# Local layers of a transformer block: new sequences on all engines, ScalarE squares from the projection's bank

**Profile.** The page is one execution under the profiler, slowest core; times in us unless marked ns, Lnnn a source line. Parts: engine busy times, 40 slices in busy tenths (PEclk is TensorE's granted clock), DMA queues, the critical chain, the costliest instruction groups (busy, mean ns, idle before and its releaser), DMA issues.

```text
span 907.8 us, 12913 instructions; the slowest of 8 cores (902.6 to 907.8 us)
## 1 busy us (share of the span) xinstructions
PE 643.1 (71%) x4745; PEld 393.6 (43%) x4746; DVE 628.4 (69%) x1350; ACT 475.5 (52%) x816; POOL 277.5 (31%) x241
## 2 busy tenths in 40 slices
PE   5798898689900006327788645688988998988885
PEld 2454344244500004115455212456666666666664
DVE  2675545944388886987466386488888888888882
ACT  3376546401510004653688352367677666776673
POOL 0464000570500000000556031344445455444440
PEclk9699998889965558556889875699999999999996
DMA  7274000000000000000000300311313123140110
GB/s 187 97 262 169 1 0 1 0 1 0 1 25 15 13 3 1 0 1 1 0 1 2 117 1 0 134 34 33 136 31 129 55 65 103 34 150 20 33 30 7
DMA packets 13150, 42.86 MB, mean 47 GB/s; under 512 B 3880, under 2 KB 5280, under 8 KB 10912
## 3 DMA queue, kind: packets, MB, share of 16 engines
q1 hardware_dynamic: 10960, 30.52, 10.8%
q10 hardware_dynamic: 2128, 11.52, 3.7%
HBM read 32.01 MB, written 0.13 MB: 35 GB/s over the span
## 4 chain that ended last, share of the span: by engine, by line
PE 46%; DVE 28%; ACT 11%; issue 9%; POOL 3%; DMA 2%; ACTq 1%; POOLq 0%; DVEq 0%; SPq 0%
PE ps L1651 4%; PE ps L355 4%; PE ps L246 4%; DVE big L1008 3%; PE ps L1722 3%; PE ps L1673 3%; PE ps L362 3%; PE ps L249 3%; PE ps L1732 2%; POOL big L2051 2%; DVE squares L1004 2%; PE ps L1697 2%; PE ps L678 2%; PE ps L559 2%; ACT scratch L416 2%
## 5 line engine op out<-in xcount | busy, mean ns | idle before, releaser
L467 POOL TENSOR_TENSOR scratch<-scratch,small 128x1024 f32<-128x1024 f32 x32 | 60.8, 1903 | 46.7 <-DVE small L522 46.7
L893 PE MATMUL ps<-small,constants 32*128 32x16 f32 x2 | 0.6, 380 | 88.6 <-DVE squares L1046 88.6
L2313 POOL TENSOR_SCALAR x<-x,small 128x512 f32<-128x512 f32 x4 | 6.2, 1567 | 182.3 <-PE ps L246 182.3
L267 DVE TENSOR_TENSOR xn<-ps,scratch 128x512 f32<-128x512 f32 (+1 forms) x33 | 22.1, 681 | 55.0 <-ACT scratch L262 54.9
L2051 POOL TENSOR_TENSOR big<-scratch 128x512 f32<-128x512 f32 x24 | 35.0, 1457 | 79.0 <-DVE scratch L2144 78.9
L256 ACT ACTIVATE scratch<-ps 128x512 f32<-128x512 f32 (+1 forms) x34 | 19.8, 583 | 73.5 <-PE ps L246 73.5
L1722 PE MATMUL ps<-scratch,constants 128*128 128x512 f32 x96 | 51.2, 615 | 5.7 <-ACT log_variance L1900 5.7
L2042 POOL TENSOR_TENSOR scratch<-big 128x512 f32<-128x512 f32 x24 | 30.6, 1274 | 76.1 <-issue 45.6
L1651 PE MATMUL ps<-big 128*128 128x128 f32 x384 | 49.4, 283 | 2.2 <-ACT big L1885 2.2
L522 DVE TENSOR_REDUCE small<-scratch 128x16 f32<-128x1024 f32 x32 | 39.0, 1219 | 15.8 <-ACT scratch L445 15.2
L1651 PEld LDWEIGHTS ps<-big 128*128 128x128 f32 x384 | 46.2, 197 | 4.7 <-issue 3.4
(11 more groups left out here) (363 smaller groups left out, 1899.9 us busy)
## 6 DMA issues: line engine op xcount, KB each, us to landing
big<-local_attn ACTq DMA_DIRECT2D x4, 2050.0 KB, 8.7
big<-fside SPq DMA_DIRECT2D x8, 1024.0 KB, 7.0
xn<-y SPq DMA_DIRECT2D x24, 192.0 KB, 2.6
big<-local_attn SPq DMA_DIRECT2D x2, 2050.0 KB, 8.6
big<-y SPq DMA_DIRECT2D x24, 128.0 KB, 2.3
weights<-weights_d SPq DMA_DIRECT2D x1, 2164.0 KB, 12.3
big<-local_ffn ACTq DMA_DIRECT2D x4, 537.5 KB, 3.5
constants<-constants_d SPq DMA_DIRECT2D x1, 1296.5 KB, 12.4
```

Of the source, the lines that this page charges most:

```text
L467: nc.gpsimd.tensor_tensor(by_head(prob[j % 3]), by_head(prob[j % 3]), per_head(mx[j % 2]), ALU.subtract)\
```

**Old kernel.**

| | before |
|---|---|
| time, median of 3 | 909.28 us |
| profiled execution, its own time | 909.58 us |
| its span, slowest core | 907.8 us |
| busy in the span: TensorE | 643.1 us (71%) |
| VectorE | 628.4 us (69%) |
| ScalarE | 475.5 us (52%) |
| GpSimd | 277.5 us (31%) |
| TensorE in 600 to 660 us | 53.91 us of 60, granted clock 1.00 |
| TensorE in 840 to 900 us | 49.90 us of 60, granted clock 0.92 |

**Task.**

```python
def attn_layer(x, Wqkv, qs, ksc, Wo):
    q, k, v = split_heads(x @ Wqkv)
    q = l2norm(q) * qs
    k = l2norm(k) * ksc
    q = q * cos * scale + rotate_half(q) * sin * scale
    k = k * cos / scale + rotate_half(k) * sin / scale
    out = local_attention(q, k, v)        # own window of 32 and the one before, softmax
    return out @ Wo

def ffn_layer(x, g, bln, W1, b1, W2, b2):
    hg = layer_norm(x, g, bln) @ W1 + b1
    a, gate = split(hg)
    return a * gelu(gate) @ W2 + b2

for i in range(6):
    x = attn_layer(shift_tokens(x), ...) + x
    x = ffn_layer(shift_tokens(x), ...) + x
```

**Patch.** Two things are done together. ScalarE squares queries and keys straight from banks 0 and 1, and VectorE shuffles a bank only after its square. The turns are replaced by pairs, in which each engine has a new sequence of the same operations; each operation is a function of its own, with its waits. The products for the transposed probabilities and values keep their banks, and some waits are added that the new orders need. The largest part of the diff is the split into functions; this is its core:

```diff
-        def squares_act(act, k):
-            act.wait_ge(*need("lo_qsw", k + 1))
-            nc.scalar.activation(sqq, q_sw, ACT.Square).then_inc(sem("lo_sqq"), 1)
-            act.wait_ge(*need("lo_ksw", k + 1))
-            nc.scalar.activation(sqk, k_sw, ACT.Square).then_inc(sem("lo_sqk"), 1)
-
-        def logq_act(act, n):
-            act.wait_ge(*need("lo_nq", n))
+        def query_squares_act(act, k):
+            act.wait_ge(*need("lo_q", k + 1))
+            if k > 0:
+                act.wait_ge(*need("lo_nq", k))
+            nc.scalar.activation(sqq, bank(0), ACT.Square).then_inc(sem("lo_sqq"), 1)
+
+        def key_squares_act(act, k):
+            act.wait_ge(*need("lo_k", k + 1))
+            if k > 0:
+                act.wait_ge(*need("lo_nk", k))
+            nc.scalar.activation(sqk, bank(1), ACT.Square).then_inc(sem("lo_sqk"), 1)
+
...
+        def local_pair_act(act, p):
+            if is_step(2 * p + 1):
+                query_squares_act(act, 2 * p + 1)
+            if is_step(2 * p):
+                rootk_act(act, 2 * p)
+            if is_step(2 * p + 1):
+                key_squares_act(act, 2 * p + 1)
+            if is_step(2 * p - 1):
+                probs_act(act, 2 * p - 1, 1)
+                outputs_act(act, 2 * p - 1, 0)
+            if is_step(2 * p):
+                values_act(act, 2 * p)
+            if is_step(2 * p - 1):
+                outputs_act(act, 2 * p - 1, 1)
+            if is_step(2 * p + 1):
+                logq_act(act, 2 * p + 1)
+            if is_step(2 * p):
+                exp_act(act, 2 * p, 0)
+            if is_block(p - 1):
+                ff_kept_act(act, p - 1)
+            if is_step(2 * p + 1):
+                rootq_act(act, 2 * p + 1)
+            if is_block(p - 1):
+                ff_square_act(act, p - 1)
+            if is_step(2 * p + 1):
+                logk_act(act, 2 * p + 1)
+            if is_block(p - 1):
+                ff_log_act(act, p - 1)
+                ff_root_act(act, p - 1)
+            if is_step(2 * p + 1):
+                rootk_act(act, 2 * p + 1)
+            if is_step(2 * p):
+                exp_act(act, 2 * p, 1)
+            if is_block(p - 1):
+                ff_gelu_table_act(act)
+                ff_gelu_act(act, p - 1, 0)
+                ff_gelu_act(act, p - 1, 1)
+            if is_step(2 * p):
+                probs_act(act, 2 * p, 0)
+            if is_block(p - 1):
+                ff_gelu_act(act, p - 1, 2)
+                exp_table_act(act)
+            if is_step(2 * p + 1):
+                exp_act(act, 2 * p + 1, 0)
+            if is_block(p - 1):
+                next_kept_act(act, p - 1)
+            if is_step(2 * p + 1):
+                values_act(act, 2 * p + 1)
+            if is_step(2 * p):
+                probs_act(act, 2 * p, 1)
+            if is_step(2 * p + 2):
+                query_squares_act(act, 2 * p + 2)
+                key_squares_act(act, 2 * p + 2)
+            if is_step(2 * p):
+                outputs_act(act, 2 * p, 0)
+                outputs_act(act, 2 * p, 1)
+            if is_step(2 * p + 2):
+                logq_act(act, 2 * p + 2)
+            if is_step(2 * p + 1):
+                exp_act(act, 2 * p + 1, 1)
+            if is_step(2 * p + 2):
+                rootq_act(act, 2 * p + 2)
+            if is_step(2 * p + 1):
+                probs_act(act, 2 * p + 1, 0)
+            if is_step(2 * p + 2):
+                logk_act(act, 2 * p + 2)
 
         def local_act(act):
...
-        def local_turn_pool(pool, k):
-            n = k + 1
+        def sin_queries_pool(pool, k):
             l, blk, quad = place_of(k)
             pool.wait_ge(*need("lo_tables", 2 * l + blk + 1))
-            pool.wait_ge(*need("lo_qsw", n))
-            if n > 1:
-                pool.wait_ge(*need("lo_qbd1", n - 1))
+            pool.wait_ge(*need("lo_qsw", k + 1))
+            if k > 0:
+                pool.wait_ge(*need("lo_qa", k))
             nc.gpsimd.tensor_tensor(by_pair(uq), by_pair(q_sw), shared_table(1, blk), ALU.mult).then_inc(sem("lo_uq"), 1)
-            pool.wait_ge(*need("lo_ksw", n))
+
+        def sin_keys_pool(pool, k):
+            l, blk, quad = place_of(k)
+            pool.wait_ge(*need("lo_tables", 2 * l + blk + 1))
+            pool.wait_ge(*need("lo_ksw", k + 1))
+            if k > 0:
+                pool.wait_ge(*need("lo_ka", k))
             nc.gpsimd.tensor_tensor(by_pair(uk), by_pair(k_sw), shared_table(3, blk), ALU.mult).then_inc(sem("lo_uk"), 1)
-            pool.wait_ge(*need("lo_uk", n))
-            pool.wait_ge(*need("lo_ku", n))
+
+        def add_keys_pool(pool, k):
+            pool.wait_ge(*need("lo_uk", k + 1))
+            pool.wait_ge(*need("lo_ku", k + 1))
             nc.gpsimd.tensor_tensor(tk, tk, uk, ALU.add).then_inc(sem("lo_ka"), 1)
-            pool.wait_ge(*need("lo_qa", n))
-            pool.wait_ge(*need("lo_ka", n))
-            pool.wait_ge(*need("lo_rq", n))
+
+        def rotate_queries_pool(pool, k):
+            pool.wait_ge(*need("lo_qa", k + 1))
+            pool.wait_ge(*need("lo_rq", k + 1))
+            if k > 1:
+                pool.wait_ge(*need("lo_s", 2 * (k - 1)))
             nc.gpsimd.tensor_tensor(q_rot[k % 2], tq, rq, ALU.mult).then_inc(sem("lo_qbd1"), 1)
...
+        def local_pair_pool(pool, p):
+            if is_step(2 * p - 3):
+                sin_queries_pool(pool, 2 * p - 3)
+            if is_block(p - 3):
+                next_tables_pool(pool, p - 3)
+            if is_step(2 * p - 3):
+                sin_keys_pool(pool, 2 * p - 3)
+                add_keys_pool(pool, 2 * p - 3)
+                rotate_queries_pool(pool, 2 * p - 3)
+            if is_step(2 * p - 2):
+                sin_queries_pool(pool, 2 * p - 2)
+                sin_keys_pool(pool, 2 * p - 2)
+                add_keys_pool(pool, 2 * p - 2)
+                rotate_queries_pool(pool, 2 * p - 2)
 
         def local_pool(pool):
             pool.wait_ge(sem("lo_zeroed"), 1)
...
-        def swap_dve(dve, k):
-
-            for product, src, dst, signal, squared in (("lo_q", bank(0), q_sw, "lo_qsw", "lo_sqq"),
-                                                       ("lo_k", bank(1), k_sw, "lo_ksw", "lo_sqk")):
-                dve.wait_ge(*need(product, k + 1))
-                if k > 0:
-                    dve.wait_ge(*need(squared, k))
-                nc.vector.stream_shuffle(dst, src, PARTNER).then_inc(sem(signal), 1)
+        def swap_queries_dve(dve, k):
+            dve.wait_ge(*need("lo_sqq", k + 1))
+            if k > 0:
+                dve.wait_ge(*need("lo_uq", k))
+            nc.vector.stream_shuffle(q_sw, bank(0), PARTNER).then_inc(sem("lo_qsw"), 1)
+
+        def swap_keys_dve(dve, k):
+            dve.wait_ge(*need("lo_sqk", k + 1))
+            if k > 0:
+                dve.wait_ge(*need("lo_uk", k))
+            nc.vector.stream_shuffle(k_sw, bank(1), PARTNER).then_inc(sem("lo_ksw"), 1)
+
+        def cos_queries_dve(dve, k):
+            l, blk, quad = place_of(k)
+            dve.wait_ge(*need("lo_tables", 2 * l + blk + 1))
+            if k > 0:
+                dve.wait_ge(*need("lo_qbd1", k))
+            nc.vector.tensor_tensor(by_pair(tq), by_pair(bank(0)), shared_table(0, blk), ALU.mult).then_inc(sem("lo_qu"), 1)
 
         def cos_keys_dve(dve, k):
             l, blk, quad = place_of(k)
             dve.wait_ge(*need("lo_tables", 2 * l + blk + 1))
+            if k > 0:
+                dve.wait_ge(*need("lo_kr", k))
             nc.vector.tensor_tensor(by_pair(tk), by_pair(bank(1)), shared_table(2, blk), ALU.mult).then_inc(sem("lo_ku"), 1)
 
...
+        def add_queries_dve(dve, k):
+            dve.wait_ge(*need("lo_uq", k + 1))
+            dve.wait_ge(*need("lo_qu", k + 1))
+            nc.vector.tensor_tensor(tq, tq, uq, ALU.add).then_inc(sem("lo_qa"), 1)
+
...
+        def local_pair_pe(pe, p):
+            if is_step(2 * p - 2):
+                attend_pe(pe, 2 * p - 2, 0)
+            if is_block(p - 2):
+                ff_down_pe(pe, p - 2)
+            if is_step(2 * p - 2):
+                turned_pe(pe, 2 * p - 2, 1)
+            if is_step(2 * p - 1):
+                scores_pe(pe, 2 * p - 1, 1)
+            if is_step(2 * p):
+                query_pe(pe, 2 * p)
+                key_pe(pe, 2 * p)
+            if is_step(2 * p - 2):
+                attend_pe(pe, 2 * p - 2, 1)
+            if is_step(2 * p):
+                query_norms_pe(pe, 2 * p)
+                values_pe(pe, 2 * p)
+            if is_step(2 * p - 1):
+                turned_pe(pe, 2 * p - 1, 0)
+            if is_step(2 * p):
+                key_norms_pe(pe, 2 * p)
+            if is_step(2 * p + 1):
+                query_pe(pe, 2 * p + 1)
+            if is_step(2 * p - 2):
+                output_pe(pe, 2 * p - 2)
+            if is_step(2 * p + 1):
+                key_pe(pe, 2 * p + 1)
+            if is_step(2 * p - 1):
+                turned_pe(pe, 2 * p - 1, 1)
```

(205 more changed lines are left out.)

315 lines of the change are left out of this document (77 added, 238 removed).

**Outcome.** The edit saved 3.4% of the run time.

The changed kernel takes 881.26 us (median of 4, 880.25 to 882.35), against 909.93 us for the kernel before beside it: a ratio of 0.9658, interval 0.9599 to 0.9716, so 28.7 us faster by the medians. 894 us had been predicted, a gain of 15.3. In some executions of these kernels the cores of one die were disturbed; ratios go by the others.

The account below looks back on a forecast made before the run. The prediction took TensorE to bound the local layers (busy 53.24 of 60 us). From 909.3 us it took 17 for the rotated-query wait and added 2 for new waits: 894 us, range 880 to 911.

Parts of the forecast that it names:

- the 15 us of the sum: Whole kernel: 909.3 us, less 17 for the rotated-query wait, plus 2 for new waits, gives 894; a gain of 15.3.
- TensorE bounds the stage, and no order of the same work saves more than 12 x 2.9 = 35 us: Local layers, 12 pairs: TensorE sets the pace, working 22.7 us and idling 2.9 of a 25.6 us pair.
- TensorE's wait for the rotated queries goes, 1.39 x 12 = 17 us: Before the odd step's scores: the wait for GpSimd's product, 13.9 us over some 10 pairs, goes, taking 17 us off.
- The new order puts values, a transposition and the up product ahead of these scores: TensorE's order before the odd step's scores: these operations come first and, with VectorE's earlier addition, shorten the 1.39 us wait.
- The squares cost ScalarE the same, the bank is held longer, and that is worth nothing in the sum: ScalarE's query and key squares: same cost within 0.05 us; longer bank hold covered only where TensorE has other work.
- New small waits take 2 us back: Local layers: VectorE has 3 us of play in a 24.2 us pair; small new waits cost 2 us over the stage.
- VectorE's own work stays, 21.3 us a pair: Local layers: VectorE's work is unchanged at 21.3 us a pair, leaving 3 us of play in a pair of 24.2.

**Why the prediction missed the size of the gain.**

The main cause of the outcome is that the new sequences and the squares from the bank, together, take most of the waiting out of TensorE's list: between 600 and 840 us its waits fell from 23.6 to 8.6 us, and a pair of steps (one block of a layer with a feed-forward, 12 in all) went from 25.28 to 23.07 us. Neither does it alone. The two parts, apart and together (medians in us; the kernel before took 909.2 to 909.9 beside them):

| | old squares | squares from the bank |
|---|---|---|
| old sequences | 909.2 | 912.4 |
| new sequences | 896.7 | 881.3 |

The sequences alone give 12.5 us, the squares from the bank alone give nothing (3.2 us more, in the profiled run on cores whose clock fell), and both give 28. That the sequences alone come near the 15 us of the sum is luck, as the terms below show.

- *TensorE bounds the stage, and no order of the same work saves more than 12 x 2.9 = 35 us.* The bound was a little high, as the 2.9 us of idle time came from one pair of 25.6 us: over 11 pairs it is 25.28 us with 2.53 idle, 30 us in 12. And TensorE's busy time was not quite fixed: by 215.94 of 240 us in a pair of 25.28 and 230.51 of 240 in a pair of 23.07 it fell from 22.75 to 22.16 us a pair, while its idle time fell from 2.53 to 0.91. The matmuls themselves take the same (the projections of queries and keys 278 ns each in both); more of their time overlaps.
- *TensorE's wait for the rotated queries goes, 1.39 x 12 = 17 us.* The wait went, but the term is not what its removal is worth. With the addition alone moved forward in the old kernel the wait went too, and 4 us were gained: 8.4 of the 12.5 us came back as a wait for the normalised probabilities. With the cosine product moved as well it was 5 to 6 us. The waits of the old order lie one behind the other, and when one is taken out TensorE meets the next.
- *The new order puts values, a transposition and the up product ahead of these scores.* That was misread: they stood ahead of them in the old order too, and the new one takes the first half's product with the values and the second half's transposition out from between. So the scores come earlier, and the place of VectorE's addition has little play: put back behind the second normalisation, it makes TensorE wait 2.2 us a pair, and the kernel takes 925.5 us.
- *The squares cost ScalarE the same, the bank is held longer, and that is worth nothing in the sum.* This is the step that failed most. The square itself was priced well (630 ns before, 597 from the bank). But the row that mattered was the one of ScalarE's idle time, 39.9 us in front of the query square, put down to VectorE's shuffle. An engine that works its list in order holds back all that stands behind such a wait. In the new sequences a copy that TensorE needs at once stands there. With the old squares put back in the new sequences ScalarE stood 43.5 us of 240 in front of squares, and the kernel took 896.7 us; with one square moved behind two copies it took 889.4. So of the 15.5 us 7.3 are shown to be ScalarE's list being held up at one square. Another part goes with the even step's query square, for which TensorE then waits 4.7 us over 10 pairs, some 5.6 us in 12; this is read from the trace and was not tried apart. 2 to 3 us stay unexplained. In the old sequences TensorE's waits were the same with either source of the squares, so nothing that held it up stood behind them.
- *New small waits take 2 us back.* They were larger, and old waits that the sum left out shrank by more. Per pair, the wait in front of the up product grew from 0.24 to 0.62 us and one of 0.21 us came in front of the product of probabilities and values: 7 us in 12 pairs. The waits for the logs (4.3 us of 240 before) and for the shifted tokens (3.9, now 0.8) gave some 9 us back.
- *VectorE's own work stays, 21.3 us a pair.* It fell to 20.2, by 209.96 of 240 us in a pair of 23.07. The normalisation went from a mean of 856 to 631 ns and the product of the rotated keys from 1022 to 788, while the addition went from 681 to 845. What that gave was not tried apart. It doesn't explain the part of the squares, as with the old squares put back VectorE is busy only 19.5 us a pair (193.51 of 240 us, a pair of 24.24) and the kernel is slower. And 2.2 us a pair less for VectorE in the old kernel gave 6 to 7 us in all, so an estimate for 1.1 us from that is some 3 us.

The Trainium skill, "PSUM — Partial Sum Buffer", section "Engine vs sequencer instructions", calls the queues of ScalarE, VectorE and GpSimd strict FIFO. The runs agree: moving one square behind two copies on ScalarE, with the same work and the same waits, gave 7.3 us.

Which of the other moves of the sequences make their 12.5 us is not settled. Two moves on VectorE gave at most 6 us or so of it in the old kernel. The new sequences of TensorE and ScalarE were not tried apart from each other. TensorE's clock has no part in the steady stretch: on core 4 it was granted 1.00 from 600 to 840 us before and after.

**What to carry to other kernels.**

Where several engines with fixed lists pass work round, the longest wait of the bounding engine is no measure of what its removal brings; its sum of waits bounds the gain as long as its busy time stays, and a single move gives a part of it (here 4 us where the wait added up to 17). Before pricing an operation whose input changes, look at its idle time and at what stands behind it in its engine's list: a wait taken off the head of a list frees all that follows, and its worth depends on the list. Judge a new order and a changed dependence together, as one can bring nothing by itself and much with the other.

**What the runs showed of the hardware.**

- TensorE's granted clock stayed at 1.00 on core 4 from 600 to 840 us in the kernel before, with a wait of 1.4 us in every pair, but fell to 0.50 just after a wait of 2.2 us in the kernel with the addition put late. A wait of 1.4 us is not always safe: in the old sequences with squares from the bank, core 5 fell to 0.50 for some 3 us just after one of 1.39 us that ended at 755.10 us, while others of its kind left it at 1.00. In the kernel with the late addition the scores behind the wait took 1.52 us in place of 0.88. The pair grew by 26.16 - 23.07 = 3.1 us, more than the wait.
- The copy of the shifted tokens on VectorE (64 x 128) takes a mean of 985 ns in the kernel before, where GpSimd multiplies at the same time, 604 in the kernel after and 225 in the new sequences with the old squares. One such case of before in the timeline; the copy ends 0.09 us after GpSimd's product:

```profile
...
744.07 1.26 POOL L2047 TENSOR_TENSOR scratch<-scratch 128x512 f32<-128x512 f32 x1 [0.50 <-DVE scratch L2099]
...
744.44 0.98 DVE L2119 COPY y<-z 64x127 f32<-64x127 f32 x1
...
```

By the Trainium skill, "SBUF — State Buffer", section "Who interferes with whom", the two engines share a pair of ports under an exclusive lock; it counts copies among the VectorE operations that can take the shared pair, and then the engine that issues later is blocked for the other's whole instruction. The copy's end right behind GpSimd's agrees with it. What this gave to the gain was not measured apart.
